# Attention products of two half-chunks in one burst, scores in four PSUM banks

**Profiler page.** How to read it: one execution, slowest core, us unless ns; L and a number is a source line. 1 busy time by engine, 2 the same in 40 slices (tenths; PEclk the granted TensorE clock), 3 DMA queues, 4 the chain that set the end, 5 groups by cost and what they waited for, 6 DMA issues and landing times.

```text
span 1696.2 us, 32998 instructions; the slowest of 8 cores (1692.7 to 1696.2 us)
## 1 busy us (share of the span) xinstructions
PE 1634.7 (96%) x9936; PEld 769.5 (45%) x9936; DVE 895.6 (53%) x1701; ACT 959.8 (57%) x3009; POOL 478.1 (28%) x346
## 2 busy tenths in 40 slices
PE   4989999999999999999999999999999999999986
PEld 1434444444444444444444444444444444444433
DVE  3145535363554636455463654646466474664565
ACT  2524565656556565655656566665655656556663
POOL 2003223222222312323232322323232332333333
PEclk9989999999999999999999999999999999999998
DMA  9972524436263443624335352443525334251424
GB/s 179 186 180 54 137 78 109 122 75 166 46 138 95 98 128 79 166 41 125 107 94 137 73 141 66 107 124 72 168 39 129 102 89 143 65 136 29 109 66 109
DMA packets 290392, 182.59 MB, mean 108 GB/s; under 512 B 263600, under 2 KB 263600, under 8 KB 288688
## 3 DMA queue, kind: packets, MB, share of 16 engines
q1 hardware_dynamic: 287056, 162.66, 38.7%
q0 software_dynamic: 3168, 17.83, 5.7%
HBM read 95.51 MB, written 33.55 MB: 76 GB/s over the span
## 4 chain that ended last, share of the span: by engine, by line
PE 78%; ACT 9%; DVE 7%; issue 4%; DMA 1%; DVEq 0%; ACTq 0%; POOL 0%; POOLq 0%
PE B L434 20%; PE B L561 13%; PE B L573 12%; PE B L531 12%; PE B L446 9%; ACT Ex L939 6%; PE B L535 3%; PE B L422 2%; DVE negm L775 2%; PE B L514 2%; PE B L476 2%; PE B L507 1%; ACT L939 1%; PE B L493 1%; DVE z L800 1%
## 5 line engine op out<-in xcount | busy, mean ns | idle before, releaser
L939 ACT ACTIVATE Ex<-B,negm 128x128 bf16<-128x128 f32 x992 | 354.5, 382 | 391.4 <-DVE negm L775 391.3
L379 POOL TENSOR_TENSOR Ex<-Ex,rz 128x1024 bf16<-128x1024 bf16 x124 | 235.1, 1896 | 879.9 <-DVE rz L798 875.0
L919 ACT ACTIVATE H_rot<-B,small 128x512 bf16<-128x512 f32 x480 | 326.9, 689 | 162.9 <-PE B L561 162.3
L561 PE MATMUL B<-P_fm,V 128*128 128x512 bf16 x1024 | 297.4, 379 | 1.1 <-DVE P_fm L738 1.1
L573 PE MATMUL B<-H_rot,U 128*128 128x512 bf16 x960 | 278.2, 379 | 0.9 <-ACT H_rot L919 0.9
L531 PE MATMUL B<-wo,attn 128*128 128x512 bf16 x1024 | 246.8, 385 | 14.8 <-DVE attn L807 10.1
L446 PE MATMUL B<-wv,xn_fm 128*128 128x512 bf16 x1024 | 240.8, 379 | 0.0
L434 PE MATMUL B<-xn_fm,wq 128*128 128x512 bf16 x1024 | 235.8, 382 | 3.6 <-ACT q_fm L926 2.2
L434 PE MATMUL B<-xn_fm,wk 128*128 128x512 bf16 x1024 | 230.9, 379 | 0.0
L392 POOL TENSOR_TENSOR out_st<-out_st,bob 128x1024 f32<-128x1024 f32 x64 | 149.4, 2350 | 284.5 <-DMA out_st<-L_attn_hidden_states 280.6
L939 ACT ACTIVATION_READ_ACCUMULATOR Ex<-B,negm 128x1 f32 x992 | 219.3, 221 | 0.0
(11 more groups left out here) (79 smaller groups left out, 1568.3 us busy)
## 6 DMA issues: line engine op xcount, KB each, us to landing
out_st<-L_attn_hidden_states SPq DMA_DIRECT2D x64, 512.0 KB, 4.3
out<-out_st SPq DMA_DIRECT2D x64, 512.0 KB, 3.2
x_ring<-L_attn_hidden_states SPq DMA_DIRECT2D x56, 512.0 KB, 8.5
x_ring<-L_attn_hidden_states POOLq DMA_DIRECT2D x8, 512.0 KB, 17.3
V<-L_ffn_V POOLq DMA_DIRECT2D x2, 1024.0 KB, 24.4
U<-L_ffn_U POOLq DMA_DIRECT2D x2, 1024.0 KB, 30.3
wq<-L_attn_wq POOLq DMA_DIRECT2D x2, 1024.0 KB, 32.3
wk<-L_attn_wk POOLq DMA_DIRECT2D x2, 1024.0 KB, 44.1
```

The source lines that it names most:

```text
L379: gp.tensor_tensor(e, e, rz1[:, 8 * (n % 2):8 * (n % 2) + 8].unsqueeze(2) .to_broadcast([128, 8, 128]), ALU.mult).then_inc(p_norm, 1)
L561: mm = pe.matmul(out[:], V1[:, (g * 2 + rc) * 128:(g * 2 + rc + 1) * 128], P_fm[:, rc * 512:(rc + 1) * 512], start=(rc == 0), stop=(rc == 1))
L919: ac.activation(h_of(i, g), B[b][:], AF.Gelu_apprx_tanh, bias=b1_f[:, g:g + 1]).then_inc(read[b], 1)
L939: ex = ac.activation(ex_of(n)[:, (4 * r + p) * 128:(4 * r + p + 1) * 128], B[S_EVEN + r][:, p * 128:(p + 1) * 128], AF.Exp, bias=negm[:, o ...
```

**Old kernel.**

| what | value |
|---|---|
| median of 3 timed runs | 1726.04 us (1696.96 to 1981.01) |
| profiled execution: its own time | 1697.98 us |
| its span on the slowest core (core 3) | 1696.2 us |
| busy: PE / DVE / ACT / POOL | 96% / 53% / 57% / 28% |
| granted TensorE clock, mean of the cores | 0.990 to 0.992 |
| k products: 1024 matmuls of 128x512 | 230.9 us busy, 0.225 us each |
| chain that ended last | PE 78%, ACT 9%, DVE 7%, issue 4%, DMA 1% |
| PE, first and last of 40 slices | 4 and 6 tenths; 8 to 9 between |

**Reference program.**

```python
def layer(x):                                  # [8, 8192, 1024]
    xn = layernorm(x)
    q, k, v = (proj(xn, w) for w in (wq, wk, wv))      # 16 heads of 64, 64 chunks of 128
    intra = softmax(q @ k.T / 8) @ v                   # inside each chunk
    inter = softmax(causal(q @ mean(k).T / 8)) @ mean(v)   # to the chunk means
    attn = (intra + inter) @ wo.T
    ffn = gelu((xn @ U1) @ V1 + b1) @ U2 @ V2          # rank 256, width 4096
    return x + attn + ffn
```

**Change tried.** Two half-chunks are taken together. `attention(i)` has four rounds instead of eight steps; in each, TensorE does the attention products of up to two earlier half-chunks (first the products with the means of both, then those with the own chunk), the scores of two, and then seven or eight dense products in the order of `DENSE`. Scores have four banks, by the parity of n; attention products and means have ring banks. Their evacuation (`av_out`) goes from VectorE to ScalarE. Half-chunks 5, 6 and 7 are finished in `ffn(i+1)`, in which both output products of chunk 2 and 3 now also lie. `E2`, `negm2`, `z2`, `rz2` and the transposed `AT` have two buffers. At the start, the first tile of x is loaded by the SP queue, statistics and normalisation go tile by tile, the first four transposes are evacuated by ScalarE into a buffer of their own in two banks, and transposes 4 to 7 follow the last four k products. The first scores move from there into the first round. `attention_alone` keeps its order on TensorE, with four score banks and evacuation on ScalarE.

```diff
+SCORE = ((3, 4), (5, 6))
+FFN_AT = {4: "out20", 7: "out21", 10: "means", 13: "out30", 16: "out31"}
+DENSE = (("qk1", "qk2", "qk3", "v0", "v1", "qk4", "qk5"),
+         ("qk6", "qk7", "qk8", "v2", "v3", "qk9", "qk10", "qk11"),
+         ("qk12", "v4", "o00", "o01", "qk13", "v5", "p0"),
+         ("qk14", "v6", "o10", "o11", "qk15", "v7", "p1"))
...
+    E2 = [sb("E2", [128, 512], F32)[:], xn_tm[:, 1024:2048].bitcast(F32)]
...
             def attention(i):          # TensorE
+                for d in range(4):
+                    n = 8 * i + 2 * d
+                    if d == 0:
...
+                        qk(i + 1, 0)
+                        if i == 0:
+                            value_means(0)
+                    av(*range(max(n - 3, 8 * i), n - 1))
+                    scores(n)
+                    scores(n + 1)
+                    scores2(n)
+                    scores2(n + 1)
+                    for item in DENSE[d]:
...
+            def av(*ns):
+                for n in ns:
+                    mean_av(n)
+                for n in ns:
+                    own_av(n)
...
             def ffn(i):
+                if i:
+                    av(8 * i - 3, 8 * i - 2)
...
             for j in range(16):        # start
                 qk(0, j)
+                if j >= 12:
+                    xn_turn(j - 8)
...
+                for d in range(4 if more else 0):          # VectorE
+                    n = 8 * i + 2 * d
+                    maxima(n)
+                    shift2(n)
+                    maxima(n + 1)
+                    inverse(n)
+                    shift2(n + 1)
+                    inverse2(n)
...
+                    if 1 <= d < 3 and i + 2 < nsc:
+                        ln_stats(4 * (i + 2) + 2 * d - 2)
+                        ln_stats(4 * (i + 2) + 2 * d - 1)
...
+            ve.memset(eps[:], 1e-5).then_inc(v_eps, 1)     # VectorE, start
...
+            ln_stats(0)
+            for t in range(1, 4):
                 ln_stats(t)
+                ln_apply(t - 1)
+            ln_apply(3)
...
+            inverse_std_of(0)          # ScalarE, start
+            inverse_std_of(1)
+            xnt_out(0)
+            inverse_std_of(2)
+            xnt_out(1)
+            inverse_std_of(3)
+            xnt_out(2)
+            xnt_out(3)
...
+                for d in range(4 if i < nsc - 1 else 0):   # ScalarE
...
+                    for m in range(max(n - 3, 8 * i), n - 1):
+                        av_out(m)
                     exponentials(n, 0)
                     exponentials(n, 1)
+                    qk_out(i + 1, todo[0])
                     exponentials2(n)
```

More of the change, by code:

```diff
@@ L30, with fill, scores @@
 VR = 6
-FFN_AT = {1: "out21", 6: "av", 9: "out30", 11: "out31", 13: "vm"}
+FFN_AT = {4: "out20", 7: "out21", 10: "means", 13: "out30", 16: "out31"}
[3 more added lines that the diff above has]
+         ("qk14", "v6", "o10", "o11", "qk15", "v7", "p1"))
 def bank_table(nsc):
     table, fills, ring = {}, [0] * 8, [0]
-    def fill(key, bank=None):
+    def fill(key, bank=None, ends=False):
         if bank is None:
-            bank = RING[ring[0]]
-            ring[0] = (ring[0] + 1) % len(RING)
+            banks = RING_END if ends else RING
+            bank = banks[ring[0] % len(banks)]
+            ring[0] += 1
         fills[bank] += 1
         table[key] = (bank, fills[bank])
[L45 to L48, removed]
+    def scores(n):
+        for r in range(2):
+            fill(("s", n, r), SCORE[n % 2][r])
     def ffn(i, first):
+        if not first:
+            fill(("av", 8 * i - 3))
+            fill(("av", 8 * i - 2))
         for g in range(32 + LAG):
@@ L54, in ffn @@
             if g == LAG and i < nsc - 1:
[L55 to L65, removed]
+                for rc in range(2):
+                    fill(("q2", i, rc), SCORE[0][rc])
+            at = None if first else FFN_AT.get(g, "")
+            if at == "means":
+                fill(("av", 8 * i - 1))
+                fill(("vm", i))
+            elif at:
+                fill(("o", i - 1, int(at[3]), int(at[4])))
     def attention(i):
[L68 to L71, removed]
+        for d in range(4):
+            n = 8 * i + 2 * d
+            if d == 0:
                 fill(("qk", i + 1, 0))
[L73 to L81, removed]
+            if n == 0:
+                fill(("vm", 0))
+            for m in range(max(n - 3, 8 * i), n - 1):
+                fill(("av", m))
+            scores(n)
+            scores(n + 1)
+            fill(("s2", n))
+            fill(("s2", n + 1))
+            for item in DENSE[d]:
+                if item[0] == "o":
+                    fill(("o", i, int(item[1]), int(item[2])))
+                else:
+                    fill((item.rstrip("0123456789"), i + 1, int(item.lstrip("qkvp"))))
             if n == 2:
@@ L84, in attention, with attention_alone @@
                 fill(("bob", 1))
[L85 to L96, removed]
+    def attention_alone(i):
+        for s in range(8):
+            n = 8 * i + s
+            scores(n)
+            fill(("s2", n), ends=True)
+            if s in (1, 3):
+                fill(("q2", i, s // 2), RING[3])
+            if s >= 4:
+                fill(("o", i, (s - 4) // 2, s % 2), ends=True)
+            if s >= 2:
+                fill(("av", n - 2), ends=True)
+        fill(("o", i, 2, 0), ends=True)
+        fill(("av", 8 * i + 6), ends=True)
+        fill(("o", i, 2, 1), ends=True)
+        fill(("av", 8 * i + 7), ends=True)
+        fill(("o", i, 3, 0), ends=True)
+        fill(("o", i, 3, 1), ends=True)
     for st in range(4):
-        fill(("xnt", st), TB)
+        fill(("xnt", st), SCORE[1][st % 2])
     for rc in range(2):
@@ L104, in bank_table @@
         fill(("qk", 0, j))
+        if j >= 12:
+            fill(("xnt", j - 8), SCORE[1][j % 2])
     for s in range(8):
         fill(("v", 0, s))
[L107 to L111, removed]
     for i in range(nsc):
@@ L114, in bank_table @@
             ffn(i, False)
[L115 to L121, removed]
+        if i < nsc - 1:
+            attention(i)
+        else:
+            attention_alone(i)
     return table
@@ L240, in st_tile, with xn_of, turned @@
         return out_st[:, (u % RR) * 1024:(u % RR + 1) * 1024]
+    def xn_of(i):
+        return xn_fm if i else xn_first
+    def turned(t):
+        cols = xn_of(t // 4)[:].rearrange("p (ec f) -> p ec f", ec=8)
+        b = bank[("xnt", t)][0]
+        return cols[:, :, t % 4 * 128:t % 4 * 128 + 128], b
     last = 8 * (nsc - 1)
@@ L252, in at_of @@
     def at_of(n):
-        return wv[:, 3072:4608] if n >= last and n % 2 else AT[:]
+        return H_rot[:, 512:2048] if n % 2 and (n % 8 != 7 or n >= last) else AT[:]
     def turn_of(n):
@@ L323, in _ @@
             sp.dma_start(out=b2_tmp, in_=b2_h.partition_broadcast(128)).then_inc(d_bob, 16)
-            for u in range(3):
-                load_res(u)
             for i in range(nsc):
                 if i:
+                    turn(8 * i - 1)
                     if i + 1 < nsc:
@@ L331, in _ @@
                     store(4 * i - 2)
+                    load_res(4 * i + 1)
                     store(4 * i - 1)
-                    load_res(4 * i + 1)
                     load_res(4 * i + 2)
-                for t in range(4 * i + 8, 4 * i + 12):
-                    load_x(t)
-                for s in range(8):
+                    for t in range(4 * i + 8, 4 * i + 12):
+                        load_x(t)
+                for s in range(7 if i < nsc - 1 else 8):
                     turn(8 * i + s)
-                    if s == (4 if i < nsc - 1 else 6):
+                    if i == 0 and s < 2:
+                        load_x(8 + 2 * s)
+                        load_x(9 + 2 * s)
+                        load_res(s)
+                    elif i == 0 and s == 2:
+                        load_res(2)
+                    if s == (5 if i < nsc - 1 else 6):
                         store(4 * i)
@@ L445, in value @@
                 for ec in range(8):
-                    mm = pe.matmul(out[:], xn_fm[:, ec * 512 + st * 128:ec * 512 + st * 128 + 128],
+                    mm = pe.matmul(out[:],
+                                   xn_of(i)[:, ec * 512 + st * 128:ec * 512 + st * 128 + 128],
                                    wv[:, (half * 8 + ec) * 512:(half * 8 + ec + 1) * 512],
@@ L453, in value_means @@
                 free_for(pe, key)
+                b = bank[key][0]
                 for cc in range(4):
@@ L510, in av, with own_av @@
                               start=(p == 0), stop=False, skip_group_check=True)
+            def own_av(n):
+                i, cc, hf = n // 8, n % 8 // 2, n % 2
+                c = 4 * i + cc
+                b = bank[("av", n)][0]
+                pe.wait_ge(*read_of(("v", i, 2 * cc + hf)))
                 for p in range(4):
@@ L545, in bias_row @@
                 for ec in range(8):
```

(143 more changed lines are left out.)

213 lines of the change are left out of this document (101 added, 112 removed).

**Predicted.** TensorE, busy in 96% of the span, was taken to bound the kernel. The sum was 1697 - 15 (bursts) - 12 (start) - 9 (end) + 4 (later bank release) = 1665 us, range 1640 to 1692.

**Outcome.** The edit cost 3.6% of the run time.

The changed kernel is slower: the ratio of its time to the kernel before is 1.0365, with a 95% interval of 1.0321 to 1.041. It took 1758.0 and 1761.0 us against 1697.0 and 1698.0 us. Some executions of either kernel run at a lower granted clock and take longer (1985.8 us at 0.839 to 0.859 in one of the changed kernel), so all times and rows of the results are of executions at 0.985 or more. The profile is of an execution that took 1756.05 us, with a span of 1754.3 us.

What follows compares the result with a forecast made beforehand.

Steps and rivals of the forecast that it cites:

- The bursts: Small attention groups in the middle: about 0.1 us lost per change of shape; fewer changes save about 15 us.
- The new waits: Second half-chunk's inter-chunk bank, released after VectorE's maxima and exponentials: 5.8 us less overlap, taken as 4 us lost.
- The start: Second super-chunk's transposes move behind the k products, in two banks with less waiting: about 12 us saved.
- The end: Last super-chunk, one wait alone 4.93 us: four score banks and evacuation on ScalarE save about 9 us.
- The way to slower that was named: Later bank release plus layer-norm statistics hold TensorE 1.2 us in each of 60 pairs: about 1733 us; slower had chance 0.08.
- what other engines gain there counts for nothing: Middle super-chunks: TensorE runs without a gap, so time can only come from its own order and both ends' gaps.

Runs made afterwards that it cites:

- five such orders put right: Changed kernel with P, statistics, one output product and its evacuation earlier, shift2 before inverse, k sums after means and chunk 3 output products: 1659.7 and 1661.5 us.

**Why the prediction was wrong.**

The cause of the outcome: in each of the middle super-chunks TensorE, which had run there nearly without a gap, now waits six or seven times, 5.9 us in a traced one, because VectorE or ScalarE reaches the piece it needs too late in its own order. With five such orders put right and every burst kept, the kernel took 1660 us in place of 1756 us, below the 1698 us of the kernel before.

The forecast of 1665 us was a sum: 15 us off for fewer changes of shape in the attention bursts, 12 us off at the start, 9 us off at the end, and 4 us on for one bank that is released later.

- **The bursts: 15 us forecast, held.** In a middle super-chunk the four small groups fell from 9.22 to 7.99 us, 1.2 us against the 1.0 us that was forecast for each of 15. The loss at a change of shape is real, and two half-chunks share it.
- **The new waits: 4 us in the sum. This is the step that failed.** The prediction looked at one wait, for the PSUM bank that holds the second half-chunk's scores against the means, which VectorE empties only behind 5.8 us of maxima and exponentials. By that figure and the 5.2 us of the three dense products that hide it, 0.6 us would stay open in each of 60 rounds, 36 us; the 4 us had no working. Measured: nothing in the second and third round of a traced super-chunk, 11.2 us in all in the first round and 4.5 us in the last, and another 12.5 us in the last for the bank of the first half-chunk, which was not in the sum. In the last round the layer-norm statistics stand ahead of all the maxima; with only these moved ahead of an evacuation the kernel took 1737.0 us, 19 us less. In the first round the load of the exponentials' table, 1.28 us, stands ahead of the exponentials that the release waits for; this cause is read from the trace and was not run alone.
- **Three waits were not in the sum at all.** The program waits until P, the low-rank product that the feed-forward reads and now the last product before it, is out of its bank before it begins the attention products that stand first there, though they do not read it: with P alone moved from the last to the fifth place of its round the kernel took 1736.4 us, 20 us less. The gelu's table load lay behind an output product of 2.2 us before, and now lies open behind two evacuations: with an output product moved up to cover it, and that product's bank emptied earlier on VectorE, the kernel took 1734.1 us, 22 us less. And the means wait for the sum over k, 4.41 us on VectorE, with their bank full: 13.7 us, which fell to 0.5 us in the run with all five orders put right.
- **The start: 12 us forecast, 11.3 us measured, in part by luck.** The part that the forecast was about, loads and transposes, became some 18 us shorter by estimate; the first super-chunk's attention and the feed-forward behind it lost about 7 us of that to waits, 3.4 us of them in one. With the waits of the middle taken out the stretch was 13.1 us shorter, and that one wait, 3.9 us there, stayed.
- **The end: 9 us forecast, wrong in sign.** The last super-chunk took 74.1 us in place of 69.6 us. The single wait of 4.93 us is gone, but output products now wait 2.8 to 3.1 us each, three of them for a PSUM bank that VectorE empties only after the next half-chunk's maxima and a second inverse. That order was in the change and was not read. TensorE's idle time there rose by only 1.4 us; the other 3.1 us are busy time, 51.4 us in place of 48.2 us for the same 337 matmuls, at a mean granted clock of 0.86 in place of 0.88. No run isolates the order, and with all middle waits out the end still took 76.0 us.
- **The way to slower that was named, 1.2 us in each of 60 rounds, 72 us, for 1733 us, came near in size.** It named the bank and the layer-norm statistics ahead of it, and the statistics were one of the causes. But it put the loss into every round; measured was about 4.6 us net in each of 14 super-chunks, spread over six places, of which that bank is two.

The prediction took it that in the middle "what other engines gain there counts for nothing", with VectorE 53% and ScalarE 57% busy. They still have much idle time, at 46% and 59%. What matters for a saturated TensorE is when each reaches a given piece, and this reordering of its products changed that on both engines at once.

**What to carry to other kernels.**

Where TensorE runs gapless, list for each moved product who empties its bank or makes its input, what stands ahead of that in the other engine's program order (statistics, a table load, an operation that itself waits for a DMA), and how much TensorE work lies between; here one such place cost as much as the shorter bursts gave, about a microsecond per super-chunk. Put the producer of a stage's first input some products before the stage (two behind P were enough here), and a long product just behind a change of ScalarE's function. When a wait is taken out, look at what the same engine holds back instead: an output product moved up by two blocks cost 22 us with VectorE's order unchanged (1779.6 us) and gave 22 us with its bank's evacuation moved up too (1734.1 us).

**What the runs showed of the hardware.**

Waits can cost clock as well. In the run with one output product moved up in the feed-forward and nothing else (1779.6 us), TensorE had idled for 2.54 us; 0.9 us later two matmuls took 0.85 us, start to start, in place of 0.43. The granted clock of these stretches (windows of 0.8, 2, 2 and 2 us) is the third number from the end of each row:

```profile
1037.20:1038.00 0.80, 0.80 (x4) 0.38 (x5) 0.00 (x0) 0.11 (x1) 0.00 (x0) 1.00 0.98 172
1038.00:1040.00 2.00, 2.00 (x7) 0.76 (x5) 0.00 (x0) 1.26 (x2) 0.00 (x0) 0.51 0.60 116
1040.00:1042.00 2.00, 2.00 (x7) 0.74 (x6) 0.00 (x0) 0.00 (x0) 0.00 (x0) 0.64 0.00 0
1042.00:1044.00 2.00, 2.00 (x11) 0.89 (x10) 0.90 (x2) 0.54 (x1) 0.00 (x0) 1.00 0.00 0
```

The engine fell to its lower level of 1.2 GHz after it had resumed, and was back at 2.4 GHz within about 4 us. It did not do so after every wait: of the 14 waits for that bank on this core, the clock fell after seven (2.1 to 4.1 us long) and stayed after seven (1.8 to 2.4 us long). The waits of 0.8 to 1.5 us in the middle of the changed kernel had no such sequel: its granted clock there is 1.00 from 212 to 1660 us. In its last super-chunk some waits had one: behind a wait of 3.04 us the eight matmuls of an output product took 3.36 us at a granted clock of 0.50, behind one of 2.82 us they took 1.72 us at 1.00. So the length of a single wait does not settle it, and no run here isolates what does.
